# LSTM state and weights in high and low parts, GpSimd making the weight parts

## The edit

A state that another step reads is also written as a high and a low float32r part by VectorE (`hidden_high`, `hidden_low`), and a state product becomes three matmuls like a token product. Its low part is used last: the gates I, G, F get their first two matmuls, then VectorE's low part is waited for. GpSimd makes the parts of all weights, token weights and state weights, between the roots of the first layers, in place of ScalarE (high) and VectorE (low); it also makes the low parts of the tokens for twelve cells. To make room, the MLP's skip buffer keeps a quarter of its size, and the rest of it lies in two older buffers, score and Wfuse. The order of the lists changes only where operations come, go or move with these.

```diff
     normalise_a:4 copy_values:7 exps:7 copy_m1:0 copy_probT:7 normalise_a:5 normalise_a:6 copy_m1:1 relu_2:0
-    copy_m1:2 normalise_a:7 relu_2:1 gates:0 copy_m1:3 tanh_cell:0 gates:2 tanh_cell:2 split_high:6 gates:4 high_W:2
+    copy_m1:2 normalise_a:7 relu_2:1 gates:0 copy_m1:3 tanh_cell:0 gates:2 tanh_cell:2 split_high:6 gates:4 
     relu_2:2 tanh_cell:4 relu_2:3 gates:6 gates:1 tanh_cell:1 tanh_cell:6 gates:3 split_high:10 gates:8 tanh_cell:8
...
-    fresh_kept:6 kept_part:6 fresh_part:1 keep_square:25 hidden:1 hidden:6 copy_first:8 rayleigh:0 split_low:10
-    fresh_part:3 fresh_part:8 hidden:8 laplacian:0 hidden:3 split_low:12 fresh_kept:10 kept_part:10 split_low:7
-    hidden:10 fresh_part:5 fresh_kept:12 kept_part:12 hidden:5 hidden:12 copy_first:14 low_W:3 fresh_kept:7
-    kept_part:7 hidden:7 copy_first:9 fresh_part:14 split_low:16 split_low:11 hidden:14 fresh_part:9 fresh_kept:16
-    kept_part:16 split_low:13 split_low:18 split_low:20 hidden:9 hidden:16 fresh_kept:11 kept_part:11 fresh_kept:18
-    hidden:11 kept_part:18 hidden:18 fresh_kept:13 kept_part:13 hidden:13 copy_first:15 fresh_kept:20 kept_part:20
-    split_low:17 hidden:20 fresh_part:15 t_res0:0 hidden:15 t_stats0:0 t_moments0:0 split_low:19 fresh_kept:17
-    t_norm0:0 t_res0:1 kept_part:17 t_stats0:1 t_moments0:1 hidden:17 split_low:21 t_stats1:0 t_moments1:0
-    fresh_kept:19 kept_part:19 t_scale:0 hidden:19 t_shift:0 t_skip:0 fresh_kept:21 kept_part:21 hidden:21 t_norm0:1
...
+    fresh_part:1 keep_square:25 hidden:1 hidden:6 copy_first:8 rayleigh:0 fresh_part:3 fresh_part:8 hidden_high:8
+    hidden:8 hidden_low:8 laplacian:0 hidden:3 fresh_kept:10 kept_part:10 hidden_high:10 hidden:10 hidden_low:10
+    fresh_part:5 fresh_kept:12 kept_part:12 hidden_high:5 hidden:5 hidden_low:5 hidden:12 copy_first:14 fresh_kept:7
+    kept_part:7 hidden:7 copy_first:9 fresh_part:14 hidden_high:14 hidden:14 hidden_low:14 fresh_part:9 fresh_kept:16
+    kept_part:16 hidden_high:9 hidden:9 hidden_low:9 hidden_high:16 hidden:16 hidden_low:16 fresh_kept:11 kept_part:11
+    fresh_kept:18 hidden_high:11 hidden:11 hidden_low:11 kept_part:18 hidden_high:18 hidden:18 hidden_low:18
+    fresh_kept:13 kept_part:13 hidden:13 copy_first:15 fresh_kept:20 kept_part:20 hidden:20 fresh_part:15 t_res0:0
+    hidden_high:15 hidden:15 hidden_low:15 t_stats0:0 t_moments0:0 fresh_kept:17 t_norm0:0 t_res0:1 kept_part:17
+    t_stats0:1 t_moments0:1 hidden_high:17 hidden:17 hidden_low:17 t_stats1:0 t_moments1:0 fresh_kept:19 kept_part:19
...
@@ -170,7 +171,9 @@
     m_shift4:7
 """
 GPSIMD = """
-    causal:0 constants:0 root:0 split_rows:0 rstd:0 rstd:1 rstd:2 rstd:3 rstd:4 rstd:5 rstd:6 rstd:7 t_rstd0:0
+    causal:0 constants:0 root:0 split_rows:0 rstd:0 split_W:0 rstd:1 split_W:1 rstd:2 split_U:1 rstd:3 split_W:2
+    rstd:4 split_U:2 rstd:5 split_W:3 rstd:6 split_U:3 rstd:7 split_low:6 split_low:10 split_low:12 split_low:7
...
         W_high=sb("W_high", [P, SKIPS, GATES, P], F32R), W_low=sb("W_low", [P, SKIPS, GATES, P], F32R),
...
+        token_low=[sb(f"token_low{n}", wide, F32R) for n in range(2)], state=sb("state", wide),
+        state_high=sb("state_high", wide, F32R), state_low=sb("state_low", wide, F32R))
 
...
              for n, b in (("x2T", "xT"), ("res3", "keyT"), ("part", "val"), ("res4", "prob"))}
+    skip = [half(t["score"][:, n], j) for n in range(2) for j in range(2)]
+    skip += [half(buf[:, :, :], j) for buf in (t["Wfuse"], sb("mlp_skip", tile)) for j in range(2)]
     mlp = dict(
         items, done=t["x1"], act_h=t["H"][:, :, :].rearrange("p (b j k) c -> p b j k c", b=RING, j=2),
-        shift=[sb(f"mlp_shift_{n}", [P, RING, PART]) for n in range(2)], skip=sb("mlp_skip", whole),
+        shift=[sb(f"mlp_shift_{n}", [P, RING, PART]) for n in range(2)], skip=skip,
...
-def weights_scalar(nc, act, t, s):
-    def high(q):
-        act.wait_ge(s["lstm_loaded"][0], 16)
-        nc.scalar.activation(t["W_high"][:, q], t["raw"][:, 0, q * GATES:(q + 1) * GATES, :], ACT.Copy) \
-            .then_inc(s["lw"]["high"], 1)
-    return dict(high_W=high)
-
-
-def weights_vector(nc, dve, t, s):
-    def low(q):
-        dve.wait_ge(s["lstm_loaded"][0], 16)
-        dve.wait_ge(s["lw"]["high"], q + 1)
-        nc.vector.tensor_tensor(t["W_low"][:, q], t["raw"][:, 0, q * GATES:(q + 1) * GATES, :], t["W_high"][:, q],
-                                ALU.subtract).then_inc(s["lw"]["low"], 1)
-    return dict(low_W=low)
+def weights_gpsimd(nc, pool, t, s):
+    def split(kind, q, n, high, low, made):
+
+        raw = t["raw"][:, kind, q * GATES:(q + 1) * GATES, :]
+        pool.wait_ge(s["lstm_loaded"][kind], 16)
+        nc.gpsimd.tensor_copy(high, raw).then_inc(made, 1)
+        pool.wait_ge(made, 2 * n + 1)
+        nc.gpsimd.tensor_tensor(low, raw, high, ALU.subtract).then_inc(made, 1)
+
+    def token_weights(q):
+        split(0, q, q, t["W_high"][:, q], t["W_low"][:, q], s["lw"]["tokens"])
+
+    def state_weights(q):
+        split(1, q, q - 1, t["U_high"][:, q - 1], t["U_low"][:, q - 1], s["lw"]["states"])
+    return dict(split_W=token_weights, split_U=state_weights)
 
...
-    return dict()
+    def split_low(c):
+        k, b = cell(c)
+        pool.wait_ge(s["token_high"][b], SPLIT.index(k) + 1)
+        nc.gpsimd.tensor_tensor(view(L["token_low"][slot(k)], k, b), tokens(t, k, b), view(L["token_high"][slot(k)], k, b), ALU.subtract) \
+            .then_inc(s["token_low"][b], 1)
+    return dict(split_low=split_low)
 
...
-            pe.wait_ge(load["lw"]["low"], CELLS[k][0])
+            pe.wait_ge(load["lw"]["tokens"], 2 * CELLS[k][0])
...
     def state_products(c):
         k, b = cell(c)
-        q = CELLS[k][0] - 1
-        pe.wait_ge(s["hidden"][b], k)
+        p, step = CELLS[k][0], kept_before(k + 1)
+        high, low = (view(L[n], k, b) for n in ("state_high", "state_low"))
         if b == 0:
-            pe.wait_ge(load["lstm_loaded"][1], 16)
-        for g in gates_of(k):
-            nc.tensor.matmul(bank(t, k, b, g), t["raw"][:, 1, q * GATES + g, :], view(L["state"], k, b), start=False, stop=True) \
+            pe.wait_ge(load["lw"]["states"], 2 * p - 2)
+        pe.wait_ge(s["state_split"][b], 2 * step - 1)
+
+        def high_products(g):
+            nc.tensor.matmul(bank(t, k, b, g), t["U_high"][:, p - 2, g, :], high, start=False, stop=False)
+            nc.tensor.matmul(bank(t, k, b, g), t["U_low"][:, p - 2, g, :], high, start=False, stop=False)
+
+        def low_product(g):
+            nc.tensor.matmul(bank(t, k, b, g), t["U_high"][:, p - 2, g, :], low, start=False, stop=True) \
                 .then_inc(s["gate_done"][b], 1)
+        *early, last = gates_of(k)
+        for g in early:
+            high_products(g)
+        pe.wait_ge(s["state_split"][b], 2 * step)
+        for g in early:
+            low_product(g)
+        high_products(last)
+        low_product(last)
     return dict(token_products=token_products, fill_products=fill_products, state_products=state_products)
...
+    def hidden_high(c):
+
+        k, b = cell(c)
+        dve.wait_ge(s["tanh"][b], k + 1)
+        dve.wait_ge(s["gate_ready"][b], gates_before(k + 1))
+        vec.tensor_tensor(view(L["state_high"], k, b), view(L["gate"][O], k, b), view(L["gate"][I], k, b), ALU.mult) \
+            .then_inc(s["state_split"][b], 1)
+
+    def hidden_low(c):
+
+        k, b = cell(c)
+        dve.wait_ge(s["state_split"][b], 2 * kept_before(k + 2) - 1)
+        dve.wait_ge(s["hidden"][b], k + 1)
+        vec.tensor_tensor(view(L["state_low"], k, b), view(L["state"], k, b), view(L["state_high"], k, b), ALU.subtract) \
+            .then_inc(s["state_split"][b], 1)
...
-        nc.vector.tensor_tensor(M["res4"][:, b], M["part"][:, b], half(M["skip"], i), ALU.add).then_inc(s["res4_ready"], 1)
+        nc.vector.tensor_tensor(M["res4"][:, b], M["part"][:, b], M["skip"][i], ALU.add).then_inc(s["res4_ready"], 1)
...
-        nc.gpsimd.tensor_tensor(half(M["skip"], i), half(t["X"], i), over(t["rep"][:, 5, :], PART), ALU.add) \
+        nc.gpsimd.tensor_tensor(M["skip"][i], half(t["X"], i), over(t["rep"][:, 5, :], PART), ALU.add) \
```

More of the change, by code:

```diff
@@ L110 @@
     copy_keys:3 copy_values:2 copy_values:3 normalise_a:0 copy_probT:2 copy_xT:4 normalise_a:1 exps:3 slopes:4
-    copy_probT:3 copy_xT:5 copy_values:4 exps:4 normalise_a:2 slopes:5 copy_probT:4 copy_xT:6 high_W:0 exps:5
-    high_W:1 copy_values:5 normalise_a:3 copy_probT:5 slopes:6 copy_xT:7 exps:6 copy_values:6 slopes:7 copy_probT:6
+    copy_probT:3 copy_xT:5 copy_values:4 exps:4 normalise_a:2 slopes:5 copy_probT:4 copy_xT:6  exps:5
+     copy_values:5 normalise_a:3 copy_probT:5 slopes:6 copy_xT:7 exps:6 copy_values:6 slopes:7 copy_probT:6
     normalise_a:4 copy_values:7 exps:7 copy_m1:0 copy_probT:7 normalise_a:5 normalise_a:6 copy_m1:1 relu_2:0
-    copy_m1:2 normalise_a:7 relu_2:1 gates:0 copy_m1:3 tanh_cell:0 gates:2 tanh_cell:2 split_high:6 gates:4 high_W:2
```

(41 more changed lines are left out.)

## The program it belongs to

```python
def step(carry, x_t):
    h, c = carry
    g = x_t @ Wih.T + h @ Whh.T + bias
    i, f, gg, o = jnp.split(g, 4, axis=-1)
    c = jax.nn.sigmoid(f) * c + jax.nn.sigmoid(i) * jnp.tanh(gg)
    h = jax.nn.sigmoid(o) * jnp.tanh(c)
...
for p in range(1, MAX_SKIP + 1):
    nw = Tv // p
    wins = h[:, :nw * p, :].reshape(Bv * nw, p, Hd)
    last = _lstm_last(Wih[p - 1], Whh[p - 1], bih[p - 1], bhh[p - 1], wins)
    idx = jnp.arange(nw) * p + (p - 1)
    h = h.at[:, idx, :].set(last.reshape(Bv, nw, Hd))
```

## Baseline

| what | value |
|---|---|
| time, median of 3 runs | 243.77 us (243.37 to 244.43) |
| profiled execution, its own time | 242.95 us |
| its span, slowest core | 241.2 us (other cores 238.7 to 240.9) |
| busy over the span | PE 89%, DVE 72%, ACT 72%, POOL 20% |
| chain that ended last, by engine | PE 60%, ACT 18%, DVE 11%, issue 6% |
| largest line of that chain | PE L1069, the state products, 8% |
| LSTM gates, ACT L1086 | 78 instructions, 564 ns each |
| POOL L833, rstd of the first layers | 8 instructions, 1025 ns each, last one at 61.83 us |
| granted clock, mean of the slowest core | 0.982 |

### Profiler output for the unedited kernel

How to read it: one execution, slowest core, us unless ns; L and a number is a source line. 1 busy time by engine, 2 the same in 40 slices (tenths; PEclk the granted TensorE clock), 3 DMA queues, 4 the chain that set the end, 5 groups by cost and what they waited for, 6 DMA issues and landing times.

```text
span 241.2 us, 4754 instructions; the slowest of 8 cores (238.7 to 241.2 us)
## 1 busy us (share of the span) xinstructions
PE 214.1 (89%) x1467; PEld 167.2 (69%) x1467; DVE 172.4 (72%) x619; ACT 174.7 (72%) x476; POOL 49.3 (20%) x81
## 2 busy tenths in 40 slices
PE   6799999999999989999999998978999897999800
PEld 2477888989886668674788786564868576689700
DVE  0159888898877477665556799899677846359993
ACT  2046799783776388857857835558698999999795
POOL 0329311111100000000000043004304020636462
PEclk9999999999999999999999999999999999999975
DMA  5999200000000000000000000000000000000023
GB/s 99 264 260 289 65 2 3 0 3 3 0 0 3 0 0 5 0 0 0 0 0 3 0 0 4 0 1 0 3 3 1 4 0 0 3 0 3 3 65 109
DMA packets 6858, 7.21 MB, mean 30 GB/s; under 512 B 1201, under 2 KB 5809, under 8 KB 6578
## 3 DMA queue, kind: packets, MB, share of 16 engines
q1 hardware_dynamic: 6544, 6.76, 10.7%
q10 hardware_dynamic: 290, 0.15, 0.2%
HBM read 5.85 MB, written 1.05 MB: 29 GB/s over the span
## 4 chain that ended last, share of the span: by engine, by line
PE 60%; ACT 18%; DVE 11%; issue 6%; DMA 2%; POOL 0%; POOLq 0%; ACTq 0%; SPq 0%; DVEq 0%
PE bank L1069 8%; ACT raw L1320 6%; PE bank L1044 4%; ACT gate L1086 3%; PE bank L703 3%; PE bank L1022 3%; PE bank L667 3%; PE bank L541 3%; PE bank L1024 3%; PE bank L1023 3%; ACT raw L1311 3%; DMA x<-in_xT_dram 2%; DVE mlp_st L293 2%; PE bank L676 2%; PE bank L1199 2%
## 5 line engine op out<-in xcount | busy, mean ns | idle before, releaser
L1086 ACT ACTIVATE gate<-bank,cols 128x512 f32<-128x512 f32 (+2 forms) x78 | 40.7, 564 | 13.6 <-PE bank L1069 10.9
L1477 POOL TENSOR_TENSOR tr_rstd<-tr_mv,half 128x4 f32<-128x4 f32 x12 | 12.2, 1022 | 131.0 <-DVE tr_mv L301 131.0
L1069 PE MATMUL bank<-state,raw 128*128 128x256 f32 (+2 forms) x96 | 28.3, 439 | 0.1
L1022 PE MATMUL bank<-token_high,W_high 128*128 128x256 f32 (+2 forms) x60 | 22.2, 371 | 1.8 <-ACT gate L1086 1.8
L1320 ACT ACTIVATE raw<-bank,tr_top 128x128 f32<-128x128 f32 x64 | 22.7, 411 | 0.0
L1069 PEld LDWEIGHTS bank<-state,raw 128*128 128x128 f32 x96 | 17.6, 190 | 6.9 <-issue 2.9
L1024 PE MATMUL bank<-token_low,W_high 128*128 128x256 f32 (+2 forms) x60 | 19.7, 328 | 0.0
L1023 PE MATMUL bank<-token_high,W_low 128*128 128x256 f32 (+2 forms) x60 | 19.6, 327 | 0.0
L1320 ACT ACTIVATION_READ_ACCUMULATOR raw<-bank,tr_top 128x1 f32 x64 | 16.1, 251 | 0.0
L1100 ACT ACTIVATE gate<-cell 128x512 f32<-128x512 f32 (+2 forms) x22 | 11.1, 511 | 6.0 <-DVE cell L1132 4.3
L833 POOL TENSOR_TENSOR rstd<-mv,half 128x4 f32<-128x4 f32 x8 | 8.2, 1025 | 30.7 <-DVE mv L301 26.6
(11 more groups left out here) (223 smaller groups left out, 572.2 us busy)
## 6 DMA issues: line engine op xcount, KB each, us to landing
raw<-in_lstm_dram SPq DMA_DIRECT2D x2, 1024.0 KB, 13.7
x<-in_xT_dram SPq DMA_DIRECT2D x4, 256.0 KB, 6.1
X<-in_x_dram SPq DMA_DIRECT2D x4, 256.0 KB, 6.0
out_dram<-x SPq DMA_DIRECT2D x8, 128.0 KB, 1.8
Wlate<-in_late_dram SPq DMA_DIRECT2D x1, 704.0 KB, 14.9
rep<-in_affine_dram SPq DMA_DIRECT2D x1, 384.0 KB, 13.4
Wfuse<-in_fuse_dram SPq DMA_DIRECT2D x2, 128.0 KB, 4.1
bg<-bpart SPq DMA_DIRECT2D x9, 0.5 KB, 1.7
```

What stands on the lines that cost most here:

```text
L1022: nc.tensor.matmul(bank(t, k, b, g), t["W_high"][:, q, g, :], high, start=True, stop=False)
L1069: nc.tensor.matmul(bank(t, k, b, g), t["raw"][:, 1, q * GATES + g, :], view(L["state"], k, b), start=False, stop=True) \
L1086: nc.scalar.activation(view(L["gate"][g], k, b), bank(t, k, b, g), ACT.Tanh if g == G else ACT.Sigmoid, bias=t["cols"][:, q * GATES + g:q ...
L1477: nc.gpsimd.tensor_tensor(rs[:, :], mv[:, 0, :, 1], t["half"][:, :], ALU.pow).then_inc(s["norms"][n]["rstd_ready"], 1)
```

## On the chip

Run time went up by 4.4%.

The changed kernel takes 254.37 us (254.09 to 254.97, 4 runs) against 243.78 us (4 runs) before: ratio 1.0435, 95% interval 1.0406 to 1.0465, or about 10.6 us slower.

The account below looks back on a forecast made before the run. TensorE was taken to bound 85 to 153 us, VectorE the LSTM's last 15 us; -2.9 (TensorE), +1.3 (tail), +0.5 (roots, late low parts) and -0.5 (low parts off VectorE) gave -1.6, 242.2 us, range 239.6 to 244.8.

Parts of the forecast that it names:

- GpSimd's weight work fits between the early roots, with 0.3 us of delay: Early layers: GpSimd's splitting of weights fits between the early reciprocal roots, with perhaps 0.3 us of delay.
- 70% of TensorE's 4.2 us is real: LSTM ahead of its tail: shorter state products save TensorE 4.2 us, of which 70% counts, -2.9 us.
- TensorE "bounds the kernel": Between about 85 and 153 us: TensorE is busy nearly all the time and the waits run mostly through its products.
- VectorE's added operations count only in the tail, 1.3 us: LSTM's tail, bound by VectorE: six operations (2.5 us) replace two low parts (1.2 us), so +1.3 us.
- The sum of 11.8 us added and 10.3 us removed: VectorE: 24 operations for twelve states add about 11.8 us, against about 10.3 us of low and weight parts removed.
- Low parts off VectorE's path -0.5 us: Around 121 us: low parts taken off VectorE's path save 0.5 us.
- late ones within a +0.5 us that the roots share: GpSimd: delayed roots and low parts that come late, as GpSimd makes them more slowly, together cost +0.5 us.
- The rival, a later first gate at 246.0 us: LSTM: first gate 0.5 us later in six serial cells, plus tail's 1.3 us, 246.0 us; slower by over 0.5%: 0.23.

## Review

### Why the prediction was wrong

The forecast was 242.2 us, 1.6 us faster; the kernel takes 254.37 us, 10.6 us slower. The cause has two halves of like size. GpSimd's new work holds up VectorE: with the weight splits alone on GpSimd the kernel took 249.07 us against 244.54 (ratio 1.0174), and with the twelve low parts alone on GpSimd 246.04 us (ratio 1.0054). And VectorE's 24 added operations lie in the path of the two halves' cell updates: added alone, with nothing else changed in the work, they made it 248.51 us against 244.42 (ratio 1.0168). What they were to pay for, shorter TensorE products, brought nothing: 244.63 us against 244.42, in a kernel that had only these and the later first gate that comes with them.

**GpSimd's weight work fits between the early roots, with 0.3 us of delay: wrong, 4.5 us.** The splits do fit into GpSimd's idle time, and its roots wait for nothing on GpSimd. But they run exactly when VectorE makes the shift and the normalisation that follow each root. Those took 0.15 and 0.34 us before; beside the seven splits of the changed kernel they took 0.45 and 0.65 us on the mean, and the time from the first to the eighth root of the first layers grew from 36.20 to 40.70 us on every core. When GpSimd's seven splits were replaced by memsets at the same places, 10.4 us of them against 13.2 us, the stretch was 36.58 us and the kernel took 244.89 us against 244.54; so it is not GpSimd's queue that costs, but for the most part what its reading does to the VectorE operations beside it. The Trainium skill, SBUF — State Buffer, section "Who interferes with whom", says that a VectorE instruction with two SBUF inputs contends with a GpSimd instruction that reads SBUF and not with one that only writes it, and calls the contention an exclusive lock. The trace agrees: one shift took 0.55 us and ended 0.02 us after GpSimd's cast, another, issued 0.10 us behind a subtraction of 1.27 us, took 1.20 us, and beside memsets it took 0.151 us.

The trace of the kernel before had it already. While GpSimd made two skip tiles, one VectorE operation took twice its 0.42 us:

```profile
143.18 1.63 POOL L1665 TENSOR_TENSOR mlp_skip<-X,rep 128x256 f32<-128x256 f32 x2 [1.23 <-DVE X L1379]
143.20 0.69 DVE L1386 TENSOR_TENSOR probT<-bank,X 128x512 f32<-128x512 f32 x1
143.81 0.42 DVE L1130 TENSOR_TENSOR gate<-gate,cell 128x256 f32<-128x256 f32 x1
...
144.26 0.83 DVE L1132 TENSOR_TENSOR cell<-gate 128x256 f32<-128x256 f32 x1
```

The first of the three reads one input from PSUM and keeps its usual 0.69 us; the last, with both inputs in SBUF, ends at 145.09, after GpSimd's 144.81. The middle one has both inputs in SBUF too, but it was issued at 143.81, ahead of GpSimd's second tile (143.88): it kept its 0.42 us, and GpSimd's tile took 0.93 us where the first had taken 0.73 and where six later ones took 4.15 us together, 0.69 us each. So it goes both ways: here the one that was issued later was held up. Here it was one operation in a run; the change made it the rule.

**70% of TensorE's 4.2 us is real: wrong, none of it showed.** That the products get shorter was right (0.57 to 0.46 us at 336 columns), and with the short products TensorE was busy for 60.0 instead of 61.9 of 65 us in the LSTM. That TensorE "bounds the kernel" there was read from its busy time and its share of the chain. In the cell that was looked at, the four gates of ScalarE took 1.83 us instead of 2.18 and so followed the faster products, but the first of them started 0.52 us later, and the third, which the cell value waits for, still ended 0.3 us later. In the kernel with the short products alone the LSTM took 0.3 us less, a step of the transformer behind it 0.6 us more, and the whole the same (ratio 1.0002, interval 0.9980 to 1.0024).

**VectorE's added operations count only in the tail, 1.3 us: wrong, 4.1 us alone, and most of it ahead of the tail.** The sum of 11.8 us added and 10.3 us removed was right as busy time and useless as cost. A cell's state, cell value and tanh alternate between VectorE and ScalarE for two halves in one fixed order; operations put behind one half's state delay the other half's cell value, in the place looked at by 0.93 us for two added operations of 0.43 us. With the added operations alone, the stretch of the LSTM up to the transformer's first root grew by 2.8 us, where the prediction had nothing, the next one, the tail, by 0.7 us, and the one after it by 0.6 us. This last the kernel with the short products alone also showed, so it may not be theirs, and its cause stays open.

**Low parts off VectorE's path -0.5 us, late ones within a +0.5 us that the roots share: wrong, the low parts on GpSimd cost 1.3 us by the ratio when moved alone.** The low part takes GpSimd 0.85 us at 256 columns instead of 0.62 us on VectorE, and a two-input operation of VectorE beside it took 0.88 us instead of 0.42. Beside the state split they cost less: the two stretches of the LSTM grew by 4.5 us with the state split alone and by 4.7 us in the changed kernel.

**The rival, a later first gate at 246.0 us,** had the sign and not the mechanism: the gates do start 0.5 us later, but the third ends only 0.3 us later and the fourth 0.17 us, and the kernel with just that and the short products is unchanged. Its figure does not follow from its own terms either: six times 0.5 us and 1.3 us on top of 243.8 us are 248.1 us.

With the state split alone (VectorE's high and low parts, the short products and three more weight splits) the ratio was 1.0185, with the added VectorE operations alone 1.0168. How much of the remaining 0.2% is due to the three weight splits on ScalarE and VectorE was not taken apart.

### What to carry to other kernels

Idle time of GpSimd is not free when VectorE is busy: before moving work there, look at what VectorE runs in that window, whether those operations have two SBUF inputs, and whether the path goes through them; one stretched operation in the old trace is a warning. An operation with one tensor and scalar columns is not safe either, as the normalisation shows. A shorter product is worth only what it brings forward of the operation that waits for it: find which product that is, and count what the new order delays ahead of it. And an engine at 70% that sits in a chain of alternating updates pays for operations added to its list, so cost such additions by their place in the order and not by balancing sums of busy time.

### What the runs showed of the hardware

- VectorE's normalisation of 128x128 with one SBUF tensor and two scalar columns took 0.34 us alone, 0.53 us on the mean beside GpSimd's memsets and 0.65 us beside its casts and subtractions: it is held up by writes too, which the two-input shift of 128x4 was not (0.151 us beside memsets, 0.45 us beside casts and subtractions).
- The hold-up goes both ways: a GpSimd addition of 128x256 took 0.93 us when a two-input VectorE operation had been issued 0.07 us ahead of it, and 0.73 us, or 4.15 us for six in a row, when none had.
- On GpSimd a subtraction of two 128x512 tensors took 1.27 us and a cast 0.61 us; on VectorE the same subtraction took 0.68 us.
- ScalarE's gates of 128x336 from PSUM take 0.54 us each, but back to back they start 0.43 us apart where TensorE keeps ahead of them.
